# Half blocks of W2 between the relative-bias transfers of an eight-core Perceiver layer

**Trace summary.** How to read it: one execution, slowest core, us unless ns; L and a number is a source line. 1 busy time by engine, 2 the same in 40 slices (tenths; PEclk the granted TensorE clock), 3 DMA queues, 4 the chain that set the end, 5 groups by cost and what they waited for, 6 DMA issues and landing times.

```text
span 112.6 us, 2595 instructions; the slowest of 8 cores (109.5 to 112.6 us)
## 1 busy us (share of the span) xinstructions
PE 101.7 (90%) x1036; PEld 75.5 (67%) x1036; DVE 75.7 (67%) x206; ACT 60.1 (53%) x135; POOL 10.5 (9%) x19
## 2 busy tenths in 40 slices
PE   1999899799997999999999999999499997999990
PEld 1989798338545353437969877965398596997650
DVE  4440559999999346155497966976996066979941
ACT  5020358448555536998110335894654678799700
POOL 2100003323423000000001000000000006000000
PEclk9999999999999999999999999999955799999999
DMA  2889999999999999999999967752997000000002
GB/s 55 175 256 305 295 304 268 368 336 270 293 319 308 353 296 320 311 286 318 376 311 292 265 250 193 179 134 72 275 283 274 8 0 6 0 0 6 0 0 93
DMA packets 13323, 23.79 MB, mean 211 GB/s; under 512 B 892, under 2 KB 4990, under 8 KB 13312
## 3 DMA queue, kind: packets, MB, share of 16 engines
q1 hardware_dynamic: 13312, 23.63, 69.8%
HBM read 22.32 MB, written 1.31 MB: 210 GB/s over the span
## 4 chain that ended last, share of the span: by engine, by line
PE 63%; ACT 14%; DVE 12%; DMA 5%; issue 2%; SPq 1%; DVEq 0%; ACTq 0%
PE s_ps L571 8%; PE t_ps L529 6%; PE t_ps L649 6%; PE s_ps L550 6%; PE t_ps L563 5%; DMA wk_area<-skew 5%; ACT xt_area L359 5%; PE t_ps L519 4%; PE t_ps L831 3%; DVE xt_area L991 3%; PE s_ps L707 3%; PE s_ps L649 2%; PE s_ps L806 2%; ACT raw_area L424 2%; DVE raw_area L988 2%
## 5 line engine op out<-in xcount | busy, mean ns | idle before, releaser
L359 ACT COPY xt_area<-t_ps 128x384 f32<-128x384 f32 (+1 forms) x26 | 10.6, 480 | 6.2 <-PE t_ps L563 6.1
L921 DVE BATCH_NORM_STATS2 kst<-raw_area 128x6 f32<-128x384 f32 (+1 forms) x26 | 12.6, 546 | 1.6 <-DMA raw_area<-in_ctx 1.5
L529 PE MATMUL t_ps<-zeros_h 128*96 128x96 f16 x160 | 9.8, 231 | 2.4 <-ACT warm L348 2.4
L563 PEld LDWEIGHTS t_ps<-ident_f,raw_area 128*128 128x128 f32 (+1 forms) x78 | 8.2, 142 | 5.1 <-issue 4.8
L571 PE MATMUL s_ps<-xt_area,a_sb 128*64 128x512 f32 (+1 forms) x48 | 9.8, 516 | 1.5 <-ACT xt_area L359 1.5
L529 PEld LDWEIGHTS t_ps<-zeros_h 128*96 128x96 f16 x160 | 9.5, 146 | 2.4 <-POOL ident_f L317 2.4
L563 PE MATMUL t_ps<-ident_f,raw_area 128*128 128x128 f32 (+1 forms) x78 | 10.7, 275 | 0.2 <-ACT xt_area L359 0.2
L417 ACT ACTIVATE junk<-raw_area 128x1024 f16<-128x1024 f32 x8 | 8.4, 1055 | 1.0 <-DMA raw_area<-in_W2T 0.8
L331 POOL TENSOR_TENSOR krs<-kve,minus_half 128x4 f32<-128x4 f32 (+1 forms) x7 | 6.8, 965 | 23.4 <-DVE kve L929 23.4
L417 ACT ACTIVATE junk<-xt_area 128x1024 f16<-128x1024 f32 x8 | 8.4, 1053 | 0.4
L853 PE MATMUL s_ps<-awv,w1t 128*128 128x128 f16 x128 | 7.3, 219 | 0.2 <-ACT awv L490 0.2
(11 more groups left out here) (183 smaller groups left out, 188.0 us busy)
## 6 DMA issues: line engine op xcount, KB each, us to landing
raw_area<-in_ctx SPq DMA_DIRECT2D x12, 384.0 KB, 10.9
xt_area<-in_W1T SPq DMA_DIRECT2D x4, 1024.0 KB, 9.6
raw_area<-in_W2T SPq DMA_DIRECT2D x4, 1024.0 KB, 13.4
wk_area<-in_xWq SPq DMA_DIRECT2D x4, 256.0 KB, 5.8
xwo<-in_xWo SPq DMA_DIRECT2D x1, 1024.0 KB, 14.2
awq<-in_aWq SPq DMA_DIRECT2D x1, 1024.0 KB, 11.0
awk<-in_aWk SPq DMA_DIRECT2D x1, 1024.0 KB, 13.4
awv<-in_aWv SPq DMA_DIRECT2D x1, 1024.0 KB, 15.3
```

Source lines behind the costliest of these rows:

```text
L359: act.copy(xT[j // CH][:, :, u, at:at + m], tb[i % 3][:, 0:KC * P].rearrange("p (c k) -> p c k", c=KC)[:, :, 0:m]).then_inc(s["key_taken"], 1)
L529: pe.matmul(bank[0:96, 0:96], zeros_h[:, :], zeros_h[:, :], start=True, stop=True)
L563: ins = pe.transpose(tb[i % 3][:, c * P:c * P + m], raw[0:m, u, j, c * P:(c + 1) * P], ident_f[0:m, 0:m])
L921: dve.bn_stats(kst[0:m, g, k, :], raw[0:m, u, j, 0:DC]).then_inc(s["key_stats"], 1)
```

**Timings so far.**

| | before |
|---|---|
| median of 2 runs | 113.86 us |
| profiled execution, its own time | 114.28 us |
| its span on the slowest core, core 6 | 112.6 us |
| spans of the 8 cores | 109.5 to 112.6 us |
| mean granted TensorE clock of core 6 | 0.970 |
| PE, DVE, ACT busy | 101.7, 75.7, 60.1 us |
| moved by DMA | 23.79 MB |

**Reference program.**

```python
# self-attention, x is (16, 64, 512), 16 heads of 32
scores = jnp.einsum('bhid,bhjd->bhij', q, k) / math.sqrt(dh)
scores = jnp.clip(scores, -100000.0, 100000.0)
rel_pos = rel_emb[pos_idx]                     # pos_idx = i - j + max_seq - 1
scores = scores + jnp.einsum('bhid,ijd->bhij', q, rel_pos)
attn = jax.nn.softmax(scores, axis=-1)
...
# feed-forward
def _ternary(w):
    scale = jnp.maximum(jnp.mean(jnp.abs(w)), 1e-08)
    w_t = jnp.clip(jnp.round(w / scale), -1.0, 1.0)
    return w + jax.lax.stop_gradient(w_t - w)
h = jnp.einsum('bsd,fd->bsf', x, _ternary(W1)) + b1
h = jax.nn.gelu(h, approximate=False)
out = jnp.einsum('bsf,df->bsd', h, _ternary(W2)) + b2
```

**Patch.** The first two blocks of W2 are issued as before. The third (`w2raw[2]`), which was issued right after them, is cut in two halves of 512 KB: one goes out behind the store of the first half of the bias, the other behind the store of the second. The order of the four bias transfers changes too: before it was store 0, store 1, load 0, load 1; now it is store 0, load 0, store 1, load 1. `awo` and the fourth block follow as before. ScalarE waits for 32 on the semaphore of the third block, whose two halves add 16 each.

```diff
             sp.wait_ge(s["weighted"], NCH)
-            for i in range(4):
-                if i == 3:
-                    for half in range(2):
-                        skew_store(sp, half)
-                    for half in range(2):
-                        skew_load(sp, half)
-                    weight(awo[:, :, :], "aWo", "awo_loaded")
-                src = A["W2T"].rearrange("(c p) f -> p c f", p=P)[:, i * (KF // 4):(i + 1) * (KF // 4), :]
-                sp.dma_start(w2raw[i], src).then_inc(w2_loaded[i], 16)
+
+            def second_weight(i, first, n):
+
+                src = A["W2T"].rearrange("(c p) f -> p c f", p=P)[:, i * (KF // 4) + first:i * (KF // 4) + first + n, :]
+                sp.dma_start(w2raw[i][:, first:first + n, :], src).then_inc(w2_loaded[i], 16)
+
+            second_weight(0, 0, 4)
+            second_weight(1, 0, 4)
+            skew_store(sp, 0)
+            second_weight(2, 0, 2)
+            skew_load(sp, 0)
+            skew_store(sp, 1)
+            second_weight(2, 2, 2)
+            skew_load(sp, 1)
+            weight(awo[:, :, :], "aWo", "awo_loaded")
+            second_weight(3, 0, 4)
             sp.wait_ge(s["xv_ps"], 3)
...
             def magnitudes(i, halves=(0, 1)):
 
-                act.wait_ge((w1_loaded + w2_loaded)[i], 16)
+                act.wait_ge((w1_loaded + w2_loaded)[i], 32 if i == 6 else 16)
```

**Outcome.** New time over old: 1.0389, so slower.

The changed kernel takes 118.45 us (median of 11 runs, 117.17 to 120.2) against 114.25 us before (10 runs, 113.35 to 115.13): ratio 1.0389, 95% interval 1.0334 to 1.0444. It is slower by some 4.2 us.

What follows compares the result with a forecast made beforehand. The prediction took two transfer chains to meet at the change, the bias before softmax and the fourth block of W2, the latter deciding: 113.86 + 0.5 = 114.4 us, with softmax's 0.7 us gain overridden; range 112.0 to 116.1 us.

Steps and rivals of the forecast that it cites:

- The first load lands some 2 us earlier: Bias chain, slowest core: the first load, issued at 71.14 us, lands in 3 to 4 us instead of 5.62 us.
- SyncE stops for the landed first store, which moves the second store by 1.7 us: SyncE's bias transfers: waiting for the landed first store moves the second store from 70.02 us to about 71.7 us.
- The second load follows by the same 1.7 us: SyncE's queue: second load, awo and fourth block of W2 follow the second store in order, 1.7 us later.
- the softmax gain 0.7 us: Softmax behind the bias: VectorE can use about 1.4 us of the earlier load, the second half returns part; gain 0.7 us.
- The fourth block of W2 decides, 0.5 us later: ScalarE's first rounding of W2 starts near 93.9 us, 0.5 us later, overriding softmax's 0.7 us gain.
- 1.5 us for ScalarE's table and warm call: ScalarE, between the end of its two sums near 92.4 us and the first rounding near 93.9 us: 1.5 us.
- The way out to the faster side: Fourth block no later, TensorE's gap before it shrinks, clock holds: about 2 us go, to 111.8 us; faster by over 2%: 0.12.

**Why the prediction was wrong.**

Forecast were 114.4 us and no change beyond 2%; measured were 118.45 us against 114.25 us, 3.9% slower (3.3 to 4.4%). The time also lies above the range, which ended at 116.1 us.

**The main cause.** The second half of the relative bias arrives late. Both of its transfers, the store to DRAM and the load back, now share SyncE's queue with 1 MB of W2 (its third block, cut in two) that used to be moved while SyncE waited for `gs`, the bias itself; and the new order makes them wait for the transfers of the first half as well. On core 6, the slowest before, VectorE adds the second half at 83.03 us in place of 79.26 us, 3.8 us later, and the span grows by 3.4 us; over the eight cores the mean delay is 4.1 us and the mean growth 4.3 us. Measured on one chip, where the kernel before takes 125.05 us and the changed one 129.63 us: with the half blocks alone, in the old order, 129.25 us; with the new order alone, 127.12 us. The half blocks by themselves cost 4.2 us, nearly the whole loss; the order by itself costs 2.1 us; together they cost 4.6 us (intervals of these differences: 0.5 to 0.7 us to either side). The losses don't add, as both delay the same thing. These times are those of cores with a granted clock near 0.83. On the cores of the same executions with a clock near 1.0, which the chip of the first measurement had throughout, the mean span grew by 3.2 us with the order alone, 4.7 us with the half blocks alone and 4.1 us with both (some 1 us to either side of each). There either part by itself brings most or all of the loss, and the order is no small part. With the old order it is the first load that is late (6.43 us to land behind both half blocks on one core), with the new one it is the second store and load.

**The first load lands some 2 us earlier: wrong.** The argument was that a half block issued at 68.2 us is largely through at 71.1 us. But the first store itself, issued ahead of that half block, took 4.26 us to land on core 6; with none behind it, before the change, it took 3.3 us on the same core. So the load was issued 0.9 us later, at 72.00 us. It took 4.6 us to land, less than the 5.62 us of before but more than the 3 to 4 us forecast, and the first half of the bias was added at 76.65 us, against 76.79 us before. Of the 2 us, 0.1 us came. On the median core that addition came 0.8 us later, not earlier.

**SyncE stops for the landed first store, which moves the second store by 1.7 us: the mechanism was right, the size short.** It moved by 2.4 us on core 6, the later landing of the first store included.

**The second load follows by the same 1.7 us: the step that failed.** The forecast carried the 1.7 us on in order, with the second store landing as fast as before, and the sum had the softmax gain 0.7 us. The second store took 5.17 us to land on core 6 and 5.96 us on the slowest core, where before it took 3.3 to 3.8 us. So the second load was issued 3.9 us later, and it took 4.87 us in place of 3.1 us on core 6. The forecast had no term for either. A part of this comes without any W2: with the new order alone, and only a 256 KB load in front of it, the second store took 5.62 us on one core and 3.7 to 5.5 us on the others. The DMA: Bandwidth & Descriptors page of the Trainium skill (Queues, rings and completion order) says that each DMA engine takes the descriptors of a queue in ring order. By that rule all that SyncE issued earlier stands in front of a bias transfer, small as it is, and the traces agree: with the half blocks in the old order the first load, 256 KB behind both of them and the second store, took 6.43 us on one core and 5.5 to 7.9 us on all, against 3.6 to 5.6 us before, when of these only the second store stood in front of it.

**The fourth block of W2 decides, 0.5 us later: wrong.** It did arrive later, by 2.7 us at its first sum (90.97 in place of 88.31 us on core 6), more than the 1.7 us forecast. But ScalarE waited only 0.21 us for it. The first rounding started 3.4 us later, not 0.5, and it did not wait for the block, before or after: the forecast added 1.5 us for ScalarE's table and warm call to the end of the sums, but the row of before says that the rounding then waited 1.22 us more for VectorE's `small`. On core 6 the chain of waits goes from the softmax over TensorE's product with `awo` and VectorE's statistics to that threshold, in both kernels, so the late softmax moved it.

**Not foreseen: the third block has a reader in front of the softmax.** ScalarE sums it ahead of the first exponential in its program. In the changed kernel this wait is 3.56 us on core 6 and moves the first exponential from 79.38 to 80.89 us. On core 6 the late second load hides it: the chain of waits that ends last runs through the load and not through this sum. How sharp that deadline is was seen with the second half block moved behind the second load: ScalarE waited up to 7.5 us and the kernel took 132.14 us where the kernel before took 124.83 us.

**The clock: no run shows it to be a part of the loss.** The way out to the faster side was that TensorE's gap shrinks and its clock holds. The gap grew instead, and between 76 and 100 us the mean granted clock was 0.79 to 0.93 on all eight cores, with stretches at 0.50 (1.2 GHz); before, five of the eight cores held 1.00 there and the others 0.86 to 0.93. So the clock did fall further. Products that fill the gap brought it back to 1.00 on cores that had 0.97 in the mean, and the time went from 129.63 to 128.81 us, a difference that the scatter doesn't resolve (0.6 +- 0.8 us by means). On the cores with a clock near 1.0 the mean span was 114.8 us with them and 114.9 us without. The products take time themselves, so this bounds the clock's part only roughly: some 1 us of it is not excluded.

**Left open.** What part of the loss ScalarE's wait for the third block has in the changed kernel was not isolated. Why a small transfer lands so much later in company was not separated either: its own core's queue and the DRAM traffic of the other seven cores, which do the same at the same time, both stand as reasons. Nor was it tried whether these half blocks cost less on a queue of their own.

**What to carry to other kernels.**

Look at what the DMA engines do in the stretch out of which a transfer is moved: here 1 MB went where nobody waited, in a stretch in which the engines then fell to a busy share of 0.10 and 0.00, and moving it behind the start of a store and load chain put it on the critical path. A chain of small dependent transfers wants the queue drained in front of it, and every link of it, the stores too, pays for what else is in flight: price each link by its landing time in that company, not in an empty queue. Look also at how much time the last link has to spare before, since that much of a delay costs nothing: with a slower TensorE the same new order cost a core 0.8 us in place of 3.2 us. When a load is moved later, look up every reader of it in each engine's program order: an off-path sum stood in front of the softmax here.

**What the runs showed of the hardware.**

- A transfer issued just behind a store delays the store: on the second chip the median core issued the first load, which waits for the landed store, 4.3 us after the start of the store with 512 KB of W2 issued behind it, and 3.9 us without. On the chip of the first measurement the first store landed in 3.2 to 3.6 us on the eight cores before, and in 3.8 to 4.5 us with the half block behind it.
- A 256 KB load from DRAM in front of a store took the store's landing from 3.3 to 3.8 us up to 3.7 to 5.6 us, on most cores more than its bytes are worth at the 200 to 300 GB/s of these stretches (about 1 us, an estimate).
- The granted clock over most of the span was 1.0 on one chip and near 0.83 on the slowest cores of two others, for the same kernel before: 114.25 us against 124.83 and 125.05 us.
